# A decoder layer's last product: its base part in three fp32r passes, its end split by halves

## The chip, the cores and the metric

One Trainium2 chip, eight cores, each running the same program on one batch element. The time is the device time in microseconds of the slowest core. Engines: TensorE (PE), VectorE (DVE), ScalarE (ACT), GpSimd (POOL) and SyncE (SP), which here only issues loads.

## The reference, cut to what matters

```python
x = _layernorm(x + attention(x, ...))            # causal self-attention, 32 heads of 16
x = _layernorm(x + cross_attention(x, ctx, ...)) # 32 heads of 128, keys from ctx and x
# the feed-forward, and the last norm
gate_logits = jnp.einsum('bsd,ed->bse', x, gate_w)
weights, selected = jax.lax.top_k(gate_logits, K)          # K = 2 of E = 8
weights = jax.nn.softmax(weights, axis=2)
result = jnp.einsum('bsd,od->bso', x, base_w) + base_b
w_full = jnp.sum(jax.nn.one_hot(selected, E) * weights[..., None], axis=2)
low = jnp.einsum('bsd,erd->ebsr', x, lora_A)               # R = 16
lora_out = jnp.einsum('ebsr,eor,bse->bso', low, lora_B, w_full)
x = _layernorm(x + result + SCALING * lora_out)
```

Each core has 128 rows (T) of 512 columns (D), in f32.

## The kernel before

Every 128x512 block of the large weights is streamed in (`raw`, four buffers), and split into a high part (`wh`, fp32r, copied by ScalarE) and a low part (`wl`, the difference, by GpSimd in line 359). A product then takes three fp32r passes: high by high, high by low and low by high. A block has four pieces of 128x512, one for each chunk of the contraction. Blocks 2 to 17 are those of the cross attention's query and output weights. Block 18 (`BASE`) is the feed-forward's base weight, block 19 (`LORA`) holds the LoRA and gate weights. Block 18 isn't split: GpSimd adds the identity to it behind all pieces (lines 362 to 365, four additions of 128x128, so that the product also carries the residual), then makes the bias rows (lines 369 to 379, on three partitions).

The cross attention runs in 16 units (u = 0 to 15) of two heads. In unit u TensorE makes the scores of unit u+1, transposes the probabilities of u (line 385), makes output products of earlier units, and multiplies the probabilities with the values. ScalarE in unit u copies the transposed probabilities (`xpth`, the high part), takes the exponentials of unit u+1, and copies weight pieces (`weights_high`), of which none is left from unit 11 on. VectorE makes maxima, the low part `xptl`, the scaling `xp` (line 1114) of unit u+1 and the split of the outputs. Each engine works its list in the order written; a wait holds all that is behind it.

The tail comes after unit 15. The second norm's variance isn't applied to x2: the rows are only centred, transposed into `x2t` (first half copied by ScalarE, second by VectorE), and the deviation goes to where it is needed. TensorE makes the gate and LoRA-A product (line 743), the base product in f32 (line 750: four chunks by two halves of 256 columns, in the two banks `FFB`), with the transpose of `wlow` (line 748) ahead of the last chunk. `wlow` is the end of VectorE's chain over the gate: inverse deviation, top two, one-hot rows, softmax, weighted LoRA-A rows (line 1202). ScalarE copies the transposed `wlow` to `lw`; then come the LoRA product (line 756, both halves) and the bias product (line 761, both halves), with the deviation as its rows (`std_cols`, transposed and copied to `std_rows`). VectorE takes statistics of both halves (line 1039), makes the last norm's factors, and the two output halves are written and stored by SyncE and ScalarE.

Of the kernel before, what the change touches and what calls it, by code (L numbers as in the profile page):

```python
# [26 lines left out]
P = 128  # L27
# [53 lines left out]
def decoder(nc, x, xt_in, context, sa_wq, sa_wkv, sa_wo, stream, lora, base_b, table, out):  # L81
    with ExitStack() as ctx:
# [118 lines left out]
        x2t_copied = [sem(f"x2t_copied{a}") for a in range(2)]  # L201
        base_skip, bias_set = sem("base_skip"), sem("bias_set")
        std_set, std_ready, std_copied, spread_set = (sem(n) for n in ("std_set", "std_ready", "std_copied", "spread_set"))
        ag_ready, top_set, top_exp, wlow_set = (sem(n) for n in ("ag_ready", "top_set", "top_exp", "wlow_set"))
# [64 lines left out]
        POOL_PIECES = [(n, j) for n in (XK, XV) for j in range(C)]  # L269
        ACT_PIECES = [piece for piece in PIECES if piece not in POOL_PIECES]  # L270

        def piece_no(n, j):
# [54 lines left out]
        def _(pool):  # L327
# [22 lines left out]
            pool.tensor_tensor(cxl[:], cx_raw[:], cxh[:].bitcast(F32), ALU.subtract).then_inc(cx_split, 1)  # L350
            for n, j in PIECES:
                if (n, j) in POOL_PIECES:
                    if j < C // 2:
                        pool.wait_ge(first_keys_in if n == XK else first_values_in, 16)
                    else:
                        pool.wait_ge(raw_in[n], 16)
                    pool.tensor_copy(piece(wh, n, j), piece(raw, n, j)).then_inc(w_hi_pool, 1)
# [3 lines left out]

            pool.wait_ge(raw_in[BASE % RAWS], raw_count(BASE))
            for c in range(C):
                skip = base_rows(c)[:, c * P:(c + 1) * P]
                pool.tensor_tensor(skip, skip, ident[:], ALU.add).then_inc(base_skip, 1)

# [11 lines left out]
            pool.wait_ge(bias_set, 5)  # L378
            pool.tensor_tensor(bias_rows[:], bias[:], bias_lo[:], ALU.add).then_inc(bias_set, 1)

        @block.tensor
        def _(pe):
# [350 lines left out]
            pe.wait_ge(raw_in[LORA % RAWS], raw_count(LORA))  # L733
            pe.wait_ge(base_skip, C)
            warm_up(WARM_NORM, IDLE)
# [8 lines left out]
            mm.then_inc(ag_ready, 1)  # L744
            for c in range(C):
                if c == C - 1:
                    pe.wait_ge(wlow_set, 1)
                    pe.transpose(LWB[:, 0:T], wlow[:], ident[:]).then_inc(lw_ready, 1)
                for a in range(2):
                    pe.matmul(FFB[a][:, 0:D // 2], x2t[:, c, :], base_rows(c)[:, HALVES[a]], start=(c == 0), stop=False,  # L750
                              skip_group_check=True)
            pe.wait_ge(std_set, 1)
            pe.transpose(IDLE[0:BIAS_ROWS, 0:T], std_cols[:].bitcast(F32), ident[:]).then_inc(std_ready, 1)
            pe.wait_ge(lw_copied, 1)
            for a in range(2):
                pe.matmul(FFB[a][:, 0:D // 2], lw[:], lora_rows()[:, HALVES[a]], start=False, stop=False,
                          skip_group_check=True)
            pe.wait_ge(std_copied, 1)
            pe.wait_ge(bias_set, 6)
            for a in range(2):  # L760
                pe.matmul(FFB[a][:, 0:D // 2], std_rows[:], bias_rows[:, HALVES[a]], start=False, stop=True,
                          skip_group_check=True).then_inc(ff_ready, 1)

        @block.scalar
        def _(act):
# [5 lines left out]
            def weights_high(count):  # L771

                for _ in range(count):
# [3 lines left out]
                    if j == 0:  # L777
# [4 lines left out]
                        if n >= SPLITS:  # L782

                            act.wait_ge(*LAST_USE(n - SPLITS))
                    copy(piece(wh, n, j), piece(raw, n, j)).then_inc(w_hi, 1)

            def LAST_USE(n):
# [136 lines left out]
            for u in range(NU):  # L924
# [11 lines left out]
                weights_high(2)  # L936
                weights_high(2)
            bring_table(ACT.Sqrt)
            deviation(1)
            act.wait_ge(x2t_ready, 1)  # L940
            copy(x2t[:, 0:2, :], X2B[0][:, 0:2 * T].rearrange("p (c n) -> p c n", c=2)).then_inc(x2t_copied[0], 1)
            bring_table(ACT.Exp)
            act.wait_ge(top_set, 1)
# [322 lines left out]
```

## Time and profile before

| | |
|---|---|
| median of 3 runs | 138.24 us (138.09 to 138.65) |
| profiled execution, its own time | 139.37 us |
| its span, slowest core (core 2) | 137.6 us |
| spans of the eight cores | 134.4 to 137.6 us |
| busy: PE, DVE, ACT, POOL | 94%, 63%, 68%, 77% |
| chain that ended last | PE 88%, DVE 4%, DMA 4% |
| load of one block, issue to landing, median | 6.0 us |

Durations and starts are those of one profiled execution, from the start of that core's span. A start on one core can't be set against a start on another; distances on one core can. Matmul records overlap, so the distance between two starts is what one costs, not its duration.

### The profile page before, as it was taken

Reading aid. Unit: us, or ns where it says so; the run is one execution under the profiler, and the core shown is the slowest. Engines: PE = TensorE matmul, PEld = TensorE weight load, DVE = VectorE, ACT = ScalarE, POOL = GpSimd, SP = SyncE. Lnnn points to the kernel's source line nnn. Section 1 sums busy time; section 2 is a strip of 40 time slices with the busy share of each in tenths; the row PEclk is TensorE's granted clock in tenths of the full one; section 3 lists DMA queues with packets and bytes.
Section 4 is the critical chain, followed back from the end, with each engine's and each line's share of the span. In section 5 each row is a group of like instructions: output and inputs, shape, how many; then the busy total and the mean of one; then the engine's idle time right before and its main releaser. Section 6 shows DMA issues by size and latency. Waiting matters only on the chain.

```text
span 137.6 us, 2502 instructions; the slowest of 8 cores (134.4 to 137.6 us)
## 1 busy us (share of the span) xinstructions
PE 128.9 (94%) x846; PEld 105.0 (76%) x846; DVE 86.4 (63%) x209; ACT 93.5 (68%) x228; POOL 106.0 (77%) x109
## 2 busy tenths in 40 slices
PE   7499999999999999999999999999999999999940
PEld 1287866676878889898899899988999888865820
DVE  0007798764622456877867777788878978437752
ACT  4002697995787899999788886999985444325251
POOL 7000799799999999999999999999999999800000
PEclk9959999999999999999999999999999999999998
DMA  3868999998854864664675584594575000000002
GB/s 100 183 168 209 279 292 208 423 319 281 302 155 162 295 202 145 267 214 136 260 255 141 219 283 110 219 300 143 198 280 164 0 0 0 0 5 0 0 0 76
DMA packets 5682, 24.06 MB, mean 175 GB/s; under 512 B 675, under 2 KB 1955, under 8 KB 3366
## 3 DMA queue, kind: packets, MB, share of 16 engines
q1 hardware_dynamic: 5526, 23.77, 54.0%
q8 instruction: 7, 0.11, 0.4%
q10 hardware_dynamic: 144, 0.13, 0.3%
q14 instruction: 5, 0.04, 0.1%
HBM read 23.64 MB, written 0.26 MB: 174 GB/s over the span
## 4 chain that ended last, share of the span: by engine, by line
PE 88%; DVE 4%; DMA 4%; issue 1%; ACT 1%; SPq 0%; DVEq 0%
PE bank L394 57%; PE bank L385 12%; DMA wq<-in_wq 4%; PE bank L418 3%; PE bank L496 3%; PE bank L750 3%; PE bank L474 2%; PE bank L523 2%; PE bank L442 1%; DVE stats L1039 1%; PE bank L463 1%; PE bank L743 1%; DVE share_of L1030 1%; PE bank L426 1%; PE bank L435 1%
## 5 line engine op out<-in xcount | busy, mean ns | idle before, releaser
L359 POOL TENSOR_TENSOR wl<-raw,wh 128x512 fp32r<-128x512 f32 x72 | 90.2, 1307 | 0.6
L769 ACT ACTIVATE wh<-raw 128x512 fp32r<-128x512 f32 x64 | 35.5, 632 | 0.5 <-PE bank L394 0.5
L769 ACT ACTIVATE xpth<-bank 128x512 fp32r<-128x512 f32 x16 | 9.6, 600 | 13.2 <-PE bank L385 13.2
L394 PE MATMUL bank<-wh,xtl 128*128 128x512 f32 x40 | 17.0, 426 | 0.0
L394 PE MATMUL bank<-wh,xth 128*128 128x512 f32 x40 | 15.8, 394 | 0.0
L394 PE MATMUL bank<-wl,xth 128*128 128x512 f32 x40 | 15.7, 394 | 0.0
L1114 DVE TENSOR_SCALAR xp<-bank,xsum 128x256 f32<-128x256 f32 x32 | 14.0, 480 | 0.6
L857 ACT ACTIVATE bank<-bank,xmax 128x256 f32<-128x256 f32 x32 | 14.3, 449 | 0.0
L970 DVE TENSOR_TENSOR xptl<-bank,xpth 128x512 fp32r<-128x512 f32 x16 | 11.0, 687 | 4.5 <-ACT xpth L769 4.4
L1105 DVE TENSOR_REDUCE xmax<-bank 128x2 f32<-128x512 f32 x16 | 11.0, 686 | 3.7 <-PE bank L394 3.7
L394 PE MATMUL bank<-wl,xoh 128*128 128x512 f32 x32 | 13.0, 408 | 0.0
L394 PE MATMUL bank<-wh,xoh 128*128 128x512 f32 x32 | 12.5, 391 | 0.0
L1126 DVE CAST xoh<-bank 128x256 fp32r<-128x256 f32 x16 | 6.8, 424 | 6.7 <-PE bank L394 6.5
L394 PE MATMUL bank<-wh,xol 128*128 128x512 f32 x32 | 10.5, 390 | 0.0
L385 PE MATMUL bank<-ident,xp 128*128 128x128 f32 x64 | 9.6, 273 | 0.0
L394 PE MATMUL bank<-kh,xql 128*128 128x256 f32 x32 | 9.5, 297 | 0.0
L348 POOL CAST cxh<-cx_raw 128x512 fp32r<-128x512 f32 x1 | 0.6, 610 | 11.1 <-DMA cx_raw<-in_context 11.1
L394 PE MATMUL bank<-kh,xqh 128*128 128x256 f32 x32 | 9.1, 284 | 0.0
L394 PE MATMUL bank<-kl,xqh 128*128 128x256 f32 x32 | 9.0, 283 | 0.0
L803 ACT ACTIVATE probs<-bank,smax 128x128 f32<-128x128 f32 x32 | 8.9, 377 | 0.1
L394 PEld LDWEIGHTS bank<-wh,xth 128*128 128x128 f32 x40 | 7.5, 188 | 1.8
L394 PEld LDWEIGHTS bank<-wl,xth 128*128 128x128 f32 x40 | 7.6, 189 | 1.1
(154 smaller groups left out, 288.1 us busy)
## 6 DMA issues: line engine op xcount, KB each, us to landing
raw<-in_stream SPq DMA_DIRECT2D x17, 1024.0 KB, 6.0
raw<-in_stream SPq DMA_DIRECT2D x4, 512.0 KB, 11.3
wq<-in_wq SPq DMA_DIRECT2D x4, 256.0 KB, 4.9
wo<-in_wo SPq DMA_DIRECT2D x1, 1024.0 KB, 11.7
raw<-in_lora SPq DMA_DIRECT2D x1, 528.0 KB, 3.5
wkv<-in_wkv SPq DMA_DIRECT2D x2, 256.0 KB, 5.6
xt<-in_xt SPq DMA_DIRECT2D x1, 256.0 KB, 3.1
cx_raw<-in_context SPq DMA_DIRECT2D x1, 256.0 KB, 5.5
```

The lines of the kernel that those rows point to most:

```text
L359: pool.tensor_tensor(piece(wl, n, j), piece(raw, n, j), piece(wh, n, j).bitcast(F32), ALU.subtract).then_inc(w_split, 1)
L385: last = pe.transpose(dst[:, j * P:(j + 1) * P], s, ident[:])
L394: mm = pe.matmul(o, l, r, start=(first and i == 0), stop=(last and i == len(ops) - 1), skip_group_check=True)
L418: mm = pe.matmul(QB[a][:, 0:D // 2], xt[:, c, :], wq[:, a, c, :], start=(c == 0), stop=(c == C - 1), skip_group_check=True)
L496: mm = pe.matmul(o[quad * QUAD:(quad + 1) * QUAD, 0:T], stationary(w, (1 - e) * HD), pt[:, w % 4, i, :], start=(e == 0), stop=(e == 1), sk ...
L769: return act.activation(o, i, ACT.Copy, scale=scale)
L803: last = act.activation(probs[:, g % 2, i, :], SC[g % len(SC)][:, i * T:(i + 1) * T], ACT.Exp, bias=smax[:, g % len(SC), i:i + 1])
L857: last = act.activation(s, s, ACT.Exp, bias=xmax[:, u % 2, j:j + 1], accum_out=xsum[:, u % 2, 0, j:j + 1])
L970: return dve.tensor_tensor(o, whole, high.bitcast(F32), ALU.subtract)
L1105: dve.tensor_reduce(xmax[:, u % 2, :], XS[u % 2][:, :].rearrange("p (j k) -> p j k", j=2), AX_X, ALU.max, negate=True).then_inc(xmax_set, 1)
L1114: last = dve.tensor_scalar(xp[:, u % 2, j, :], XS[u % 2][:, j * KEYS:(j + 1) * KEYS], xsum[:, u % 2, 1, j:j + 1], None, ALU.mult)
L1126: dve.tensor_copy(xoh[:, u % OUT_SLOTS], XO[:, 0:2 * T]).then_inc(xo_hi, 1)
```

## The change

The base block is split like the others: ScalarE copies its high part in units 12 and 13, two pieces in each, into `wh[0]`, after waiting for the identity's additions (`base_skip`); GpSimd makes its low part behind the pieces of block 17, and the four additions move from behind block 17's pieces to ahead of them. The base product has 24 passes of 256 columns: 16 with the high part of x2 (by the low and high weights), then 8 with the low part of x2 by the high weights. x2's high part is copied by ScalarE (first half, from the PSUM bank) and GpSimd (second half, from `x2t`); both low parts are GpSimd's, behind its bias rows. The LoRA and bias products of half 0 now come before those of half 1.

```diff
+        BASE_SLOT = BASE % SPLITS
@@ gpsimd
             for n, j in PIECES:
+                if (n, j) == (BASE - 1, 0):
+                    pool.wait_ge(raw_in[BASE % RAWS], raw_count(BASE))
+                    for c in range(C):
+                        skip = base_rows(c)[:, c * P:(c + 1) * P]
+                        pool.tensor_tensor(skip, skip, ident[:], ALU.add).then_inc(base_skip, 1)
...
-            pool.wait_ge(raw_in[BASE % RAWS], raw_count(BASE))
             for c in range(C):
-                skip = base_rows(c)[:, c * P:(c + 1) * P]
-                pool.tensor_tensor(skip, skip, ident[:], ALU.add).then_inc(base_skip, 1)
+                pool.wait_ge(base_hi, c + 1)
+                pool.tensor_tensor(wl[BASE_SLOT][:, c, :], base_rows(c), wh[BASE_SLOT][:, c, :].bitcast(F32),
+                                   ALU.subtract).then_inc(base_split, 1)
...
+            pool.wait_ge(x2t_copied[1], 1)
+            pool.tensor_copy(xth[:, 2:4, :], x2t[:, 2:4, :]).then_inc(x2_hi[1], 1)
+            for a in range(2):
+                s = slice(2 * a, 2 * a + 2)
+                pool.wait_ge(x2_hi[a], 1)
+                pool.tensor_tensor(xtl[:, s, :], x2t[:, s, :], xth[:, s, :].bitcast(F32), ALU.subtract)\
+                    .then_inc(x2_split[a], 1)
@@ tensor
-            pe.wait_ge(base_skip, C)
+            pe.wait_ge(base_split, C)
...
             for c in range(C):
+                if c % 2 == 0:
+                    pe.wait_ge(x2_hi[c // 2], 1)
+                for a in range(2):
+                    run(FFB[a][:, 0:D // 2], [(xth[:, c, :], wl[BASE_SLOT][:, c, HALVES[a]]),
+                                              (xth[:, c, :], wh[BASE_SLOT][:, c, HALVES[a]])], c == 0, False)
+            for c in range(C):
+                if c % 2 == 0:
+                    pe.wait_ge(x2_split[c // 2], 1)
                 if c == C - 1:
                     pe.wait_ge(wlow_set, 1)
                     pe.transpose(LWB[:, 0:T], wlow[:], ident[:]).then_inc(lw_ready, 1)
                 for a in range(2):
-                    pe.matmul(FFB[a][:, 0:D // 2], x2t[:, c, :], base_rows(c)[:, HALVES[a]], start=(c == 0), stop=False,
-                              skip_group_check=True)
+                    run(FFB[a][:, 0:D // 2], [(xtl[:, c, :], wh[BASE_SLOT][:, c, HALVES[a]])], False, False)
...
             for a in range(2):
                 pe.matmul(FFB[a][:, 0:D // 2], lw[:], lora_rows()[:, HALVES[a]], start=False, stop=False,
                           skip_group_check=True)
-            pe.wait_ge(std_copied, 1)
-            pe.wait_ge(bias_set, 6)
-            for a in range(2):
+                if a == 0:
+                    pe.wait_ge(std_copied, 1)
+                    pe.wait_ge(bias_set, 6)
                 pe.matmul(FFB[a][:, 0:D // 2], std_rows[:], bias_rows[:, HALVES[a]], start=False, stop=True,
                           skip_group_check=True).then_inc(ff_ready, 1)
@@ scalar
+            def base_high(first):
+                act.wait_ge(base_skip, C)
+                if first == 0:
+                    act.wait_ge(*LAST_USE(BASE - SPLITS))
+                for c in range(first, first + 2):
+                    copy(wh[BASE_SLOT][:, c, :], base_rows(c)).then_inc(base_hi, 1)
...
                 weights_high(2)
                 weights_high(2)
+                if u in (NU - 4, NU - 3):
+                    base_high((u - (NU - 4)) * 2)
...
             copy(x2t[:, 0:2, :], X2B[0][:, 0:2 * T].rearrange("p (c n) -> p c n", c=2)).then_inc(x2t_copied[0], 1)
+            copy(xth[:, 0:2, :], X2B[0][:, 0:2 * T].rearrange("p (c n) -> p c n", c=2)).then_inc(x2_hi[0], 1)
             bring_table(ACT.Exp)
```

## Rows read from the trace of the kernel before

**Rows 1.** The spans of the cores, us, and the granted TensorE clock: two of eight.

```profile
core 0: 136.2 us, clock 0.991
...
core 2: 137.6 us, clock 0.985
```

**Rows 2.** The chain that ended last, core 2: start us, us, what.

```profile
127.21 2.59 PE bank L750 x12
...
129.91 0.87 PE bank L750 x4
```

**Rows 3.** Timeline of the tail, core 2: start us, us, engine, line, operation, count [idle before].

```profile
125.58 0.38 ACT L769 ACTIVATE x2t<-bank 128x256 f32<-128x256 f32 x1 [0.72 <-PE bank L385]
125.97 0.42 DVE L1187 COPY x2t<-bank 128x256 f32<-128x256 f32 x1 [0.53 <-PE bank L385]
...
127.05 2.75 PE L750 MATMUL bank<-raw,x2t 128*128 128x256 f32 x12
...
127.77 0.30 ACT L944 ACTIVATE share<-share,rms 128x1 f32<-128x1 f32 x1 [0.29 <-DVE share L1191]
...
129.05 0.35 DVE L1202 SCALAR_TENSOR_TENSOR wlow<-bank,share,gates 128x128 f32<-128x128 f32 x1
...
129.64 0.27 PE L748 MATMUL bank<-ident,wlow 128*128 128x128 f32 x1
...
129.82 0.21 DVE L1080 TENSOR_SCALAR std_cols<-spread,std_cols 128x1 fp32r<-128x1 f32 x1
129.95 0.28 ACT L769 ACTIVATE lw<-bank 128x128 f32<-128x128 f32 x1 [1.88 <-PE bank L748]
...
130.72 1.03 PE L756 MATMUL bank<-raw,lw 128*128 128x256 f32 x4
...
131.68 0.50 PE L761 MATMUL bank<-bias_rows,std_rows 3*128 3x256 f32 x2
132.10 0.76 DVE L1039 BATCH_NORM_STATS2 stats<-bank 128x6 f32<-128x256 f32 x2 [2.07 <-PE bank L761]
```

**Rows 4.** Timeline of core 2, TensorE, unit 13: fp32r passes of 256 columns.

```profile
109.34 0.28 PE L394 MATMUL bank<-kh,xql 128*128 128x256 f32 x1
...
109.94 0.28 PE L394 MATMUL bank<-kh,xqh 128*128 128x256 f32 x1
```

**Rows 5.** Timeline of core 0, GpSimd, from 108.4 us.

```profile
108.47 5.09 POOL L359 TENSOR_TENSOR wl<-raw,wh 128x512 fp32r<-128x512 f32 x4
113.45 1.77 POOL L365 TENSOR_TENSOR raw<-raw,ident 128x128 f32<-128x128 f32 x4
...
119.41 1.27 POOL L379 TENSOR_TENSOR bias_rows<-bias,bias_lo 3x512 fp32r<-3x512 f32 x1
```

**Rows 6.** Durations in ns, min/median/max, first and last start: VectorE L1053, GpSimd L348.

```profile
L1053 DVE TENSOR_SCALAR rms<-rms x3: 213/215/215, 33.9 to 133.6; 128x1 f32<-128x1 f32 x3
...
L348 POOL CAST cxh<-cx_raw x1: 610/610/610, 14.4 to 14.4; 128x512 fp32r<-128x512 f32 x1
```

**Rows 7.** Timeline of core 0, SyncE: the last loads.

```profile
83.60 15.32 SPq L316 DMA_DIRECT2D raw<-in_stream  x4
```

**Rows 8.** Timeline of core 0, ScalarE, units 11 to 13.

```profile
99.37 2.20 ACT L769 ACTIVATE wh<-raw 128x512 fp32r<-128x512 f32 x4 [0.50 <-PE bank L394]
...
109.50 0.60 ACT L769 ACTIVATE xpth<-bank 128x512 fp32r<-128x512 f32 x1 [2.44 <-PE bank L385]
```

**Rows 9.** Timeline of core 0, all engines, units 13 and 14.

```profile
111.24 0.88 DVE L1114 TENSOR_SCALAR xp<-bank,xsum 128x256 f32<-128x256 f32 x2
111.38 0.28 PE L394 MATMUL bank<-xpth,vl 128*128 128x256 f32 x1
...
112.81 0.60 PE L385 MATMUL bank<-ident,xp 128*128 128x128 f32 x4
```

**Rows 10.** Timeline of core 2, ScalarE and GpSimd, the same places.

```profile
110.69 0.60 ACT L769 ACTIVATE xpth<-bank 128x512 fp32r<-128x512 f32 x1 [2.44 <-PE bank L385]
...
112.56 1.75 POOL L365 TENSOR_TENSOR raw<-raw,ident 128x128 f32<-128x128 f32 x4
```

More of the change, by code:

```diff
@@ L202, in decoder @@
         base_skip, bias_set = sem("base_skip"), sem("bias_set")
+        base_hi, base_split = sem("base_hi"), sem("base_split")
+        x2_hi = [sem(f"x2_hi{a}") for a in range(2)]
+        x2_split = [sem(f"x2_split{a}") for a in range(2)]
         std_set, std_ready, std_copied, spread_set = (sem(n) for n in ("std_set", "std_ready", "std_copied", "spread_set"))
```

## The prediction, made before the changed kernel ran

> **What bounds the kernel now.** I read the spans of the cores first. They differ by more than this change can move: core 2 is the slowest, core 0 is 1.4 us shorter [rows 1]. The change has two ends far apart, so I then read the chain of waits and the timeline of the tail on core 2. Until the last product the chain is TensorE almost without a gap. In the tail it still runs through TensorE: base product, LoRA product, bias product, and only then VectorE's two statistics, back to back at 132.10 [rows 2, 3]. From there to the end nothing is touched. Beside it VectorE's gate chain ends with wlow at 129.05 + 0.35 = 129.40, 0.24 us before the transpose that reads it begins (129.64), because TensorE is still busy with 12 of the 16 base records [rows 3]. So two chains are nearly equal up to 129.6, and behind it TensorE alone is late: lw lies ready at 129.95 + 0.28 = 130.23, the LoRA product starts at 130.72. Last I read how far GpSimd stands behind TensorE in the last units of the cross attention, on two cores, since the change makes ScalarE wait there.
>
> **Part 1, the base product.** A 256 column f32 product is two records. Twelve records take 2.59 us in the chain, 0.216 each [rows 2]. An fp32r pass of the same width follows the one before by (109.94 - 109.34)/5 = 0.12 us [rows 4]. Ahead of the wlow transpose there were 12 records (2.59 us), now 16 high and 6 low passes, 22 x 0.12 = 2.64 us. That is no gain: the transpose comes at 129.69 in place of 129.64. Behind it stood 4 records (0.87 us), now 2 passes, 0.24 us. So 0.6 us of TensorE time is saved just where VectorE's chain is over, but the LoRA product also waits for lw, whose copy moves with the transpose to 130.00 to 130.28. The std transpose (std_cols ready at 129.82 + 0.21 = 130.03 [rows 3]) fits ahead of that. LoRA then starts at about 130.33, not 130.72: 0.39 gained.
>
> The row shows 0.12 us. The Trainium skill, "TensorE: Matmul & The Clock Gate", section "Back-to-back issue gap", gives for an isolated gap at full clock N/2.4 + 2.5 ns, an estimate of 0.109 us for 256 columns. By it the 22 passes would take 2.40 us, the transpose could go at about 129.49 and the gain would be 0.2 us larger.
>
> **Part 2, half by half.** From the first LoRA record to the second bias pass it takes 131.68 + 0.50 - 0.28 - 130.72 = 1.18 us [rows 3]. The same six stand there after the change, in another order, so the second bias pass starts at 130.33 + 1.18 = 131.51. The statistics started 132.10 - 131.68 = 0.42 us behind a bias pass, so the second half's start at 131.93 and last 0.76/2 = 0.38: end 132.31, before 132.86. The first half's lie ahead of it, at about 131.2 to 131.6. The bias pass of the first half now waits for std_rows behind only one LoRA half (130.33 + 0.43 = 130.76). The std transpose is done about 130.4, and a copy as long as lw's 0.28 brings std_rows at 130.7. Just in time. Queued behind this wait is the second LoRA half, so any lateness counts in full; I bound it at 0 to 0.3. Tail gain: 0.55 us, bounds 0.2 and 0.75.
>
> **Part 3, the parts of x2.** ScalarE makes one more copy of 128x256 ahead of its table load; at most the 0.38 us of the same copy [rows 3]. The exponential of the gate sat idle 0.29 for VectorE, so it comes 0 to 0.09 us late, and VectorE does three small operations before it reads it. I take 0. GpSimd starts when x2t is complete, 125.97 + 0.42 = 126.39, with a cast of 128x256, which is under the 0.61 of the 128x512 cast, about 0.35, and two subtractions at half of the 1.25 that 512 columns take [rows 3, 5, 6]: high part at 126.8, low parts at 127.4 and 128.1. TensorE wants them after 8, 16 and 20 passes from 127.05: at 128.0, 129.0 and 129.5. Covered by 1.2 us or more. If width made no difference to GpSimd, they would be ready at 127.0, 128.3 and 129.6, and the last would be late by 0.1.
>
> **Part 4, the base block's split, and the new wait.** GpSimd gets four additions of the identity moved in front of block 17, and four more subtractions behind it, and only then the bias rows. On core 0 it starts the additions now at 113.45; the four pieces of block 17 before that start at 108.47, 1.25 us each. There the moved additions start, and they end 1.77 later, at 110.24 [rows 5]. The block is there by then: its load is issued by 98.9, 9.5 us ahead [rows 7]. ScalarE comes to base_high in unit 12, and its next work is the high copy of unit 13, which starts at 109.50 after 2.44 us of idleness [rows 8]. Now it stands there until 110.28, then copies two pieces at 0.53 each (2.20 for four), and takes unit 13 at about 111.3: 1.8 us late. Queued behind it are that copy, unit 14's exponentials and so VectorE's scaling of unit 14, which ended at 111.24 + 0.88 = 112.12, 0.69 us before TensorE's transpose at 112.81 [rows 9]. The copy itself has 1.28 us of cover before the value product at 111.38 counted from its end at 110.10. So the scaling decides: TensorE loses 1.8 - 0.65 = 1.15 us on core 0. The second pair of copies falls into the next idle time and is free.
>
> On core 2 the additions stand at 112.56 and unit 13's copy at 110.69: a lag of 1.87 us against 3.95 on core 0 [rows 5, 8, 10]. The moved additions end at 112.56 - 5.0 + 1.75 = 109.3, the copies at 110.4, before 110.69. No loss. In general the loss is lag - 2.8 us. Of the eight cores, core 0 has the largest lag together with cores 1 and 6, core 2 the smallest. On core 0 the pieces of block 17 end at 113.45 + 1.7 = 115.1, and are read only behind the transposes of unit 15, a whole unit behind 112.81; the base low parts end at 120.1, some 5 us before x2's transposes; the bias rows end now at 119.41 + 1.27 = 120.68 and move by those 5.0 us to 125.7 [rows 5]. x2t is complete on core 2 at 15.7 us from unit 13's high copy (126.39 - 110.69), so on core 0 at 125.2, with the loss at 126.3. Covered on both cores, with least on core 0 (0.6 us).
>
> **The sum.** Core 2: 137.6 - 0.55 = 137.05. Core 0: 136.2 + 1.15 - 0.55 = 136.8. The profiled execution took 139.37 us, 1.77 around its span, so that execution would take 138.8. But it is 1.1 us above the median of 138.24, which stands for a slowest span of 136.5, nearer to core 0 than to core 2. There the time is set by whichever is later: a core slow by its first loads (136.5 - 0.55 = 135.9) or one whose GpSimd is late (core 0's 136.8). An execution with calmer loads would have a GpSimd somewhat less late than core 0's, so I take 136.6, and with 1.77 around it 138.4 us.
>
> **Rivals.** (a) The cover holds on the core that counts, as on core 2, and only the tail gain is seen: 138.24 - 0.55 = 137.7, from 137.4 to 137.9. For it: core 2, the slowest profiled, has no loss. Against: seven cores of eight have a larger lag. (b) Slower: the wait for base_skip hits the slowest core itself. It loses lag - 2.8 and gains 0.2 to 0.55; from a lag of about 3.4 us it is a loss, and with core 0's 3.95 on a core of 136.5 the time is 138.24 + 1.15 - 0.55 = 138.84, with the small gain 139.2. For it: core 0 is both the second slowest and the one with the largest lag. (c) GpSimd's new work beside the gate chain stretches VectorE's operations. The Newton steps of the chain take 213, 215 and 215 ns, one of them beside a working GpSimd at 33.9, two beside an idle one [rows 6], so the price is 0 by that row. If the chain's last 2 us took 10% more it would be 0.2, time 138.6. The Trainium skill, "GPSIMD Engine Reference", section "Specifications", says that contention comes with VectorE instructions that have two SBUF inputs or use both ports; the x2 parts would meet two such operations of a few elements. (d) The fp32r passes don't run at 0.12 when they alternate between two banks, but at the records' 0.216: 22 of them take 4.75 us, 2.1 more, time 140.5. The rows of 256 columns speak against it.
>
> **Chances.** A measurement of this kernel can tell about 0.5% (0.7 us) from no change. Forecast, loss by the wait about equal to the tail gain: 138.4, own range 137.9 to 138.9, chance 0.50. (a) 0.28, (b) 0.16, (c) 0.04, (d) 0.02. Faster by over 0.5% (below 137.55) is about half of (a) with a little of the forecast's low end: 0.18. Slower (above 138.93) is two thirds of (b), (d) and the forecast's upper end: 0.22. Same: 0.60. Range: 137.4 to 139.0; the low end takes in (a), the high end most of (b).
>
> **What would show it.** Part 1: 24 passes 0.12 us apart, two of them behind the wlow transpose, and the transpose within 0.1 of its distance from the gate product. Part 2: the two statistics apart, the first waiting for a bias pass and the second for another, ending about 0.55 us earlier counted from x2t. Part 4: on cores with a large lag ScalarE idle in unit 12 for the additions, its copy of unit 13 late by up to 1.8 us, and a gap of TensorE ahead of the transpose of unit 14; none on a core with a lag under 2.8. I am wrong if no core shows that gap, if GpSimd's x2 parts are what TensorE waits for, or if the slowest core is one without the gap.

## The result, and the profile after

The changed kernel takes 139.58 us, median of 14 runs, and the kernel before 138.74 in 14 runs beside it. The ratio is 1.006, with a 95% interval of 1.003 to 1.0089: slower by about 0.8 us. The forecast was 138.4, and its upper end 139.0. The three runs shown ahead (138.24) had been at the low side of the kernel before, so that 0.5 us of the distance in microseconds is theirs; by ratio the forecast was "the same", and the result is "slower". In four of the experiments (the three edits mended together, GpSimd's first low part ahead of its cast, four subtractions, the bias product as f32) the granted clock of four cores was 0.90 to 0.95, in the kernel before too, so no times are given for them, only tails, which these cores share with the others.

| | before | after |
|---|---|---|
| profiled execution, its own time | 139.37 us | 138.88 us |
| its slowest span | 137.6 us (core 2) | 137.1 us (core 5) |
| median core's span, median over the runs | 136.0 us (runs of it beside the experiments) | 136.9 us |
| start of unit 12's high copy to unit 14's | 7.9 us on all cores | 7.9 to 9.2 us |
| start of VectorE's x2t copy to wlow | 3.08 us | 3.60 us |
| ... to the LoRA product | 4.75 us | 4.75 us |
| ... to ScalarE's last output operation | 8.50 us | 8.73 us |

The last three rows are the same within 0.01 us on all eight cores of an execution, so they tell far smaller differences apart than a time does. All distances in the tail are given from that same point, the start of VectorE's copy into x2t.

The span of the slowest core after, which answers to [rows 1]:

```profile
core 5: 137.1 us, clock 0.995
```

The one profiled execution of after is shorter than that of before, whose core 2 had lost time ahead of unit 0. The median core, over all runs, is 0.9 us longer.

**Units 12 to 14 of core 1**, the timeline of ScalarE (start us, us, operation, idle before and its releaser). It answers to [rows 8]:

```profile
104.08 0.60 ACT L794 ACTIVATE xpth<-bank 128x512 fp32r<-128x512 f32 x1 [0.55 <-PE bank L403]
...
108.84 1.15 ACT L794 ACTIVATE wh<-raw 128x512 fp32r<-128x512 f32 x2 [3.25 <-POOL raw L361]
109.90 0.58 ACT L794 ACTIVATE xpth<-bank 128x512 fp32r<-128x512 f32 x1
...
113.25 0.60 ACT L794 ACTIVATE xpth<-bank 128x512 fp32r<-128x512 f32 x1 [0.82 <-PE bank L403]
```

The same stretch on GpSimd, answering to [rows 5]:

```profile
107.05 1.76 POOL L361 TENSOR_TENSOR raw<-raw,ident 128x128 f32<-128x128 f32 x4
```

And TensorE's weight queue, answering to [rows 9]:

```profile
110.53 0.19 PEld L412 LDWEIGHTS bank<-xpth,vl 128*128 128x128 f32 x1 [0.89 <-ACT xpth L794]
...
111.26 0.30 PEld L412 LDWEIGHTS bank<-xptl,vh 128*128 128x128 f32 x2 [0.19 <-DVE xptl L1006]
...
112.55 0.42 PEld L403 LDWEIGHTS bank<-ident,xp 128*128 128x128 f32 x4 [0.29 <-DVE xp L1150]
```

ScalarE stands 3.25 us in front of the base block's first copy until GpSimd's fourth addition is done (107.05 + 1.76 = 108.81). Its high copy of unit 13 starts at 109.90, 5.82 behind that of unit 12, not 3.94. TensorE then waits in three places, the last of them the transpose of unit 14, which waits for VectorE's scaling.

**The tail of core 5**, the slowest, answering to [rows 3] and [rows 4]:

```profile
125.38 0.42 DVE L1223 COPY x2t<-bank 128x256 f32<-128x256 f32 x1 [0.53 <-PE bank L403]
...
125.87 0.40 POOL L392 CAST xth<-x2t 128x256 fp32r<-128x256 f32 x1 [0.80 <-DVE x2t L1223]
...
126.22 1.42 POOL L396 TENSOR_TENSOR xtl<-x2t,xth 128x256 fp32r<-128x256 f32 x2
...
126.57 0.28 PE L412 MATMUL bank<-wh,xth 128*128 128x256 f32 x1
...
126.98 0.68 DVE L1227 TENSOR_TENSOR share<-top 128x1 f32<-128x1 f32 x1
...
128.21 0.28 PE L412 MATMUL bank<-wh,xth 128*128 128x256 f32 x1
...
128.97 0.35 DVE L1238 SCALAR_TENSOR_TENSOR wlow<-bank,share,gates 128x128 f32<-128x128 f32 x1
...
129.37 0.33 PE L774 MATMUL bank<-ident,wlow 128*128 128x128 f32 x1 [0.19 <-DVE wlow L1238]
...
129.46 0.48 PE L412 MATMUL bank<-wh,xtl 128*128 128x256 f32 x2
...
130.12 0.65 PE L781 MATMUL bank<-raw,lw 128*128 128x256 f32 x2
...
130.70 0.18 PEld L786 LDWEIGHTS bank<-bias_rows,std_rows 3*128 3x128 f32 x1 [0.33 <-ACT std_rows L794]
...
131.01 0.30 PEld L781 LDWEIGHTS bank<-raw,lw 128*128 128x128 f32 x2
...
131.12 0.43 DVE L1075 BATCH_NORM_STATS2 stats<-bank 128x6 f32<-128x256 f32 x1 [1.16 <-PE bank L786]
131.64 0.18 PEld L786 LDWEIGHTS bank<-bias_rows,std_rows 3*128 3x128 f32 x1 [0.33 <-issue]
...
132.05 0.43 DVE L1075 BATCH_NORM_STATS2 stats<-bank 128x6 f32<-128x256 f32 x1 [0.51 <-PE bank L786]
...
134.10 0.56 ACT L990 ACTIVATE y<-bank,shift,rms 128x256 f32<-128x256 f32 x1 [0.98 <-DVE shift L1245]
```

The fp32r passes follow one another 0.117 us apart, (128.21 - 126.57)/14, and two of them stand behind the wlow transpose. But VectorE's difference of the two top logits, 0.16 us long before, takes 0.68, from 126.98 to 127.66, and GpSimd's second subtraction ends at 126.22 + 1.42 = 127.64. From the first LoRA record to the second bias load it is now 1.52 us. The weight queue is idle for 0.33 us ahead of each bias load, the first time for std_rows, and the second LoRA half starts 0.31 us behind the bias load in front of it. Idle time of this queue isn't all lost. In the kernel before it was idle for as long ahead of its first bias load, on core 2:

```profile
131.68 0.29 PEld L761 LDWEIGHTS bank<-bias_rows,std_rows 3*128 3x128 f32 x2 [0.33 <-issue]
```

The bias product starts with this load, 0.31 us behind the last LoRA record (131.37), and LoRA records come 0.22 apart: what is lost there is 0.09 us. GpSimd's own parts of x2 are ready in time: TensorE waits for none of them.

### The profile page after: what moved, and what is told of

It reads as the page before. It is cut to its first block, busy times and chain, and to the rows that moved or that the text cites. A ratio compares the mean times of both kernels' runs of the same rounds, so it can differ in the third digit from the quotient of the medians.

```text
span 137.1 us, 2531 instructions; the slowest of 8 cores (135.2 to 137.1 us)
## 1 busy us (share of the span) xinstructions
PE 129.1 (94%) x854; PEld 104.3 (76%) x854; DVE 86.8 (63%) x209; ACT 96.1 (70%) x233; POOL 112.8 (82%) x116
## 4 chain that ended last, share of the span: by engine, by line
POOL 61%; DMA 14%; PE 9%; DVE 6%; SPq 3%; ACT 2%; issue 2%; ACTq 0%
POOL wl L369 59%; DMA raw<-in_stream 10%; PE bank L412 6%; DMA wkv<-in_wkv 4%; POOL wh L367 2%; PE bank L403 1%; POOL raw L361 1%; DVE stats L1075 1%; PE bank L781 1%; ACT bank L890 1%; PE bank L746 1%; SPq L289 1%; DVE share L1227 0%; ACT wh L794 0%; PE bank L786 0%
## 5 line engine op out<-in xcount | busy, mean ns | idle before, releaser
L794 ACT ACTIVATE wh<-raw 128x512 fp32r<-128x512 f32 x68 | 37.8, 631 | 4.2 <-POOL raw L361 2.4
L412 PE MATMUL bank<-wh,xtl 128*128 128x512 f32 (+1 forms) x48 | 18.4, 404 | 0.0
L412 PE MATMUL bank<-wl,xth 128*128 128x512 f32 (+1 forms) x48 | 17.8, 377 | 0.0
L412 PE MATMUL bank<-wh,xth 128*128 128x512 f32 (+1 forms) x48 | 17.7, 375 | 0.0
L412 PEld LDWEIGHTS bank<-wh,xth 128*128 128x128 f32 x48 | 9.0, 188 | 1.8
L412 PEld LDWEIGHTS bank<-wl,xth 128*128 128x128 f32 x48 | 9.1, 189 | 1.1
L412 PEld LDWEIGHTS bank<-wh,xtl 128*128 128x128 f32 x48 | 8.7, 190 | 1.1
```

Of the source, the lines that this page charges most:

```text
L412: mm = pe.matmul(o, l, r, start=(first and i == 0), stop=(last and i == len(ops) - 1), skip_group_check=True)
L794: return act.activation(o, i, ACT.Copy, scale=scale)
```

## The experiments

Each ratio is to the kernel before, run beside the experiment on the same chip.

### The base copies one unit later

```diff
-                if u in (NU - 4, NU - 3):
-                    base_high((u - (NU - 4)) * 2)
+                if u in (NU - 3, NU - 2):
+                    base_high((u - (NU - 3)) * 2)
```

> The changed kernel with ScalarE's base copies in units 13 and 14 in place of 12 and 13. Theory W (the wait for the moved additions costs time): ScalarE never stands in front of unit 13's high copy, and the distance from the start of unit 12's high copy to that of unit 14's is 7.9 us on every core, as in the kernel before; in the changed kernel it is 7.9 to 9.2 with 0.3 to 0.4 us of loss on two of its three slowest cores and 1.1 to 1.3 on two others. The time falls by about 0.5 us against the changed kernel, to a ratio of about 1.002 with the kernel before. Rival T (all of the loss is in the tail): the distance may change, the time stays at a ratio of 1.006.

Measured: ratio 1.0006 (0.9975 to 1.0037), 138.95 us. Units 12 to 14 take 7.88 to 7.90 us on all eight cores. ScalarE on core 0:

```profile
104.73 0.60 ACT L794 ACTIVATE xpth<-bank 128x512 fp32r<-128x512 f32 x1 [0.55 <-PE bank L403]
...
108.67 0.60 ACT L794 ACTIVATE xpth<-bank 128x512 fp32r<-128x512 f32 x1 [2.44 <-PE bank L403]
...
112.62 0.60 ACT L794 ACTIVATE xpth<-bank 128x512 fp32r<-128x512 f32 x1 [1.40 <-PE bank L403]
```

The high copies are again 3.94 us apart, and ScalarE is idle ahead of each, for TensorE. So by the middle values most of the loss, 0.5% of 0.6%, was the wait for the moved additions; the two intervals overlap, so that the time alone doesn't settle the share. The median core says the same: 136.2 us against 136.9 in the changed kernel and 136.0 before, which leaves the 0.2 us of the tail. So do the traces: over the eight cores, units 12 to 14 lost 0.43 us on average in the changed kernel, 0.64 and 0.54 in two kernels below that keep the early copies ("One SBUF input in place of two", "Half by half undone"), and nothing here.

This kernel showed something else. On two of its cores, where GpSimd comes later out of its bias rows, the difference of the logits is longer still, and the last output operation comes at 9.05 and 9.06, not 8.73. Core 0:

```profile
125.12 1.43 POOL L396 TENSOR_TENSOR xtl<-x2t,xth 128x256 fp32r<-128x256 f32 x2
...
125.56 1.00 DVE L1227 TENSOR_TENSOR share<-top 128x1 f32<-128x1 f32 x1
```

It starts 0.44 us behind the start of the subtractions, where on core 5 of the changed kernel it was 0.76, and takes 1.00 us; its end, 126.56, is again that of the second subtraction, 126.55. The first subtraction was over at about 125.84, half of the 1.43 us, so here the difference began beside the first and was held through the second as well. On core 3 it began beside the first too, and ended 0.13 us behind the first's end: there the cast of the indices, next but one in VectorE's list, was held through the second.

### One SBUF input in place of two

```diff
-            dve.tensor_tensor(share[:, 0:1], top[:, 1:2], top[:, 0:1], ALU.subtract).then_inc(top_set, 1)
+            dve.tensor_scalar(share[:, 0:1], top[:, 1:2], top[:, 0:1], None, ALU.subtract).then_inc(top_set, 1)
```

> The changed kernel, with VectorE's difference of the two top gate logits (128x1, 0.68 us beside GpSimd's low parts of x2, 0.16 before) as a tensor_scalar with the second logit as its per-partition scalar, so that it has one SBUF tensor input and not two. Theory C (VectorE's operation with two SBUF inputs is held until GpSimd's subtraction is over): the operation takes 0.2 us, wlow starts 3.1 us behind the start of VectorE's x2t copy (3.6 in the changed kernel, 3.08 before), and the last output operation of ScalarE starts 8.2 us behind it (8.72; 8.50 before). Rival S (any VectorE operation beside GpSimd's is slow): the 0.5 us shows up in this or the next operation and the distances stay. Time: 0.5 us under the changed kernel by C, unchanged by S.

Measured: ratio 1.0037 (1.0009 to 1.0064). Core 4:

```profile
126.17 0.42 DVE L1223 COPY x2t<-bank 128x256 f32<-128x256 f32 x1 [0.53 <-PE bank L403]
...
127.02 1.43 POOL L396 TENSOR_TENSOR xtl<-x2t,xth 128x256 fp32r<-128x256 f32 x2
...
127.78 0.21 DVE L1227 TENSOR_SCALAR share<-top 128x1 f32<-128x1 f32 x1
...
128.18 0.29 DVE L1229 CAST topf<-topi 128x2 f32<-128x2 uint32 x1
...
129.43 0.35 DVE L1238 SCALAR_TENSOR_TENSOR wlow<-bank,share,gates 128x128 f32<-128x128 f32 x1
...
130.58 0.65 PE L781 MATMUL bank<-raw,lw 128*128 128x256 f32 x2
```

The difference takes 0.21 us beside the same subtraction, wlow comes at 3.26, the LoRA product at 4.41 and the last output operation at 8.39, 0.34 less than in the changed kernel. Not all of the 0.52 us came back. 0.05 is the other form, and the cast of the indices, SBUF to SBUF, is now longer than its 0.17 and ends at 128.47, where the subtractions end at 128.45. So the 8.2 of the expectation isn't reached. In time the edit gives 0.2% by the middle values, which isn't clear of the noise.

### Half by half, alone

```diff
             for a in range(2):
                 pe.matmul(FFB[a][:, 0:D // 2], lw[:], lora_rows()[:, HALVES[a]], ...)
-            pe.wait_ge(std_copied, 1)
-            pe.wait_ge(bias_set, 6)
-            for a in range(2):
+                if a == 0:
+                    pe.wait_ge(std_copied, 1)
+                    pe.wait_ge(bias_set, 6)
                 pe.matmul(FFB[a][:, 0:D // 2], std_rows[:], bias_rows[:, HALVES[a]], ...)
```

This is an edit of the kernel before.

> The kernel before with the LoRA and bias products of half 0 ahead of those of half 1, and nothing else. The forecast's step (six products in another order take the same 1.18 us from the first to the last, the statistics of half 0 come out of the way): second bias pass 5.93 us behind the start of VectorE's x2t copy as before, last output operation at 8.12 in place of 8.50, time 0.4 us down. Rival H (each change between the f32 LoRA product and the fp32r bias product costs TensorE about 0.3 us, as in the changed kernel, where 1.52 us lie between the first LoRA record and the second bias pass): last output operation at 8.5, time unchanged.

Measured: the last output operation at 8.68, 0.18 later than before; second bias pass at 6.22 (5.93 before); ratio 0.9998 (0.9973 to 1.0024). TensorE's weight queue on core 4:

```profile
129.54 0.18 PEld L761 LDWEIGHTS bank<-bias_rows,std_rows 3*128 3x128 f32 x1 [0.33 <-ACT std_rows L769]
129.85 0.30 PEld L756 LDWEIGHTS bank<-raw,lw 128*128 128x128 f32 x2
130.48 0.18 PEld L761 LDWEIGHTS bank<-bias_rows,std_rows 3*128 3x128 f32 x1 [0.33 <-issue]
```

The forecast's step falls: the order alone costs 0.18 us. (The 8.12 of the expectation gives the step more than the prediction did. By the prediction's own times the last statistics end 0.42 + 0.38 = 0.80 us behind the start of the second bias pass, and ended 132.86 - 131.90 = 0.96 behind it before: a gain of 0.16, so 8.34.) VectorE gets its first statistics 0.43 us earlier and its second at 6.63, where before both were over at 6.89 and now at 7.06.

### Half by half undone

The changed kernel with the removed lines of the diff above restored.

> The changed kernel with the LoRA product of both halves ahead of the bias product of both, as before. Rival H (alternation costs about 0.34 us and gives 0.38 minus 0.05 back, and the wait for std_rows costs 0.15 more): last output operation 8.5 us behind the start of VectorE's x2t copy, 0.2 us less than the 8.72 of the changed kernel. The forecast's step (order costs nothing): 9.1 us, 0.4 more. The mid-kernel wait stays as it is in both. Time against the changed kernel: 0.2 us down by H, 0.4 up by the forecast.

Measured: 8.56, 0.17 less than the changed kernel; ratio 1.0027 (0.9995 to 1.0058). Both ways of asking give the same 0.17 to 0.18 us. (The 9.1 of the expectation has the same 0.38 in it; with 0.16 it is 8.89, and missed as well.)

### What makes the gaps: the type

The kernel before, half by half, with the bias product read as f32 (`.bitcast(F32)` on both operands).

> The kernel before with the products half by half, and the bias product read as f32 and not as fp32r. In the run with the halves alone TensorE's weight queue stood 0.33 us ahead of each bias pass and 0.31 ahead of the second LoRA half. If the change of type from f32 to fp32r costs that, the gaps vanish, the second bias product starts about 0.6 us earlier than without this edit and takes 0.2 us longer, and the last output operation is at 8.68 - 0.4 = 8.3 us behind the start of the x2t copy. If it is the stationary operand of 3 rows, or the wait itself, the gaps stay and it is at 8.7 or later.

TensorE's weight queue on core 4, the second LoRA half and the second bias product:

```profile
131.20 0.30 PEld L756 LDWEIGHTS bank<-raw,lw 128*128 128x128 f32 x2 [0.33 <-issue]
...
131.83 0.29 PEld L761 LDWEIGHTS bank<-bias_rows,std_rows 3*128 3x128 f32 x2 [0.33 <-issue]
```

The first of these loads is 0.33 us behind a bias product, the second 0.33 behind a LoRA product, now all f32. The gaps stay, and with twice the records the last output operation comes at 9.30. The type is not the cause.

### What makes the gaps: the rows

```diff
-                pe.matmul(FFB[a][:, 0:D // 2], std_rows[:], bias_rows[:, HALVES[a]], ...)
+                pe.matmul(FFB[a][:, 0:D // 2], xth[:, 0, :], wh[0][:, 0, HALVES[a]], ...)
```

This is against "Half by half, alone". It changes the rows of both operands, and its result leaves the bias out.

> The kernel before, half by half, with another fp32r product of the same width in place of the bias product: a stationary operand of 128 rows from x1's high part and not the 3 rows of the deviations. It leaves the bias out of the result and adds a product that does not belong there. If the 0.33 us gaps between LoRA and bias products come from the change between 128 and 3 rows in the array, they vanish, the second pass starts 0.6 us sooner and the last output operation is at about 8.1 us behind the start of the x2t copy (8.68). If they come from something else (the wait, the accumulation's end, the read semaphore), they stay and it is at 8.6 to 8.7.

Weight queue and statistics of core 4:

```profile
129.87 0.19 PEld L761 LDWEIGHTS bank<-wh,xth 128*128 128x128 f32 x1 [0.32 <-ACT std_rows L769]
...
129.98 0.31 PEld L756 LDWEIGHTS bank<-raw,lw 128*128 128x128 f32 x2
...
130.29 0.98 DVE L1039 BATCH_NORM_STATS2 stats<-bank 128x6 f32<-128x256 f32 x2 [1.63 <-PE bank L761]
130.31 0.19 PEld L761 LDWEIGHTS bank<-wh,xth 128*128 128x128 f32 x1
```

Ahead of the second LoRA half and of the second pass nothing is left of the gaps: 0.11 us from load to load where it was 0.31, and no idle time ahead of the load at 130.31. From one pass's load to the other's it is 0.44 us (129.87 to 130.31), where it was 0.94 (129.54 to 130.48): the way back and the way there cost 0.5 us together. The last output operation is at 8.29, not 8.1, because the second half is now ready before VectorE is through with the first: its two statistics (0.98 us from start to end) are what is late next. What is left ahead of the first pass is the wait for std_rows; the pass comes at the same 5.27 as with 3 rows, so the change of rows adds nothing there. So the other two gaps belong to the change between operands of 128 rows and of 3. Why a change of rows costs time isn't shown.

### GpSimd's parts of x2, alone

```diff
             pool.tensor_tensor(bias_rows[:], bias[:], bias_lo[:], ALU.add).then_inc(bias_set, 1)
...
+            pool.wait_ge(x2t_copied[1], 1)
+            pool.tensor_copy(xth[:, 2:4, :], x2t[:, 2:4, :]).then_inc(unused_hi, 1)
...
+            for a in range(2):
+                s = slice(2 * a, 2 * a + 2)
+                pool.tensor_tensor(xtl[:, s, :], x2t[:, s, :], xth[:, 2:4, :].bitcast(F32), ALU.subtract).then_inc(unused_lo, 1)
```

An edit of the kernel before; the results aren't read.

> The kernel before with GpSimd's three operations on x2 added behind its bias rows (the cast and both subtractions, whose results nothing reads), and nothing else: f32 base product, VectorE's two-input difference as before. Theory C: the difference is held until the end of the second subtraction, about 0.65 us in place of 0.16, and wlow starts 3.6 us behind the start of the x2t copy in place of 3.08; TensorE had 0.2 us in hand there, so the last output operation moves from 8.50 to about 8.75. Rival (the stretch comes from the fp32r passes, ScalarE's second copy or the new semaphores, not from GpSimd): 0.16, 3.08 and 8.50 as before.

Measured: wlow at 3.43, the last output operation at 8.73. Core 3:

```profile
124.97 0.42 DVE L1196 COPY x2t<-bank 128x256 f32<-128x256 f32 x1 [0.53 <-PE bank L394]
...
126.01 1.41 POOL L388 TENSOR_TENSOR xtl<-x2t,xth 128x256 fp32r<-128x256 f32 x2
...
126.57 0.18 DVE L1200 TENSOR_TENSOR share<-top 128x1 f32<-128x1 f32 x1
...
126.94 0.51 DVE L1202 CAST topf<-topi 128x2 f32<-128x2 uint32 x1
```

The size at the end is as expected, 0.23 us, with nothing of the new base product in the kernel. (That it equals the 0.23 us between 8.73 and 8.50 is chance: in the changed kernel the hold uses up what the shorter base product gains, and the 0.23 us come with the order of the products.) But another operation pays. The difference starts at 126.57, inside GpSimd's first subtraction (which ends after half of 1.41, at 126.72), and isn't held beyond that; the cast starts in the second and ends at 127.45, the subtraction at 127.42. The expectation of 0.65 us for the difference missed: which operation is held depends on where it falls.

### Four subtractions in place of two

```diff
-            for a in range(2):
-                s = slice(2 * a, 2 * a + 2)
-                pool.wait_ge(x2_hi[a], 1)
-                pool.tensor_tensor(xtl[:, s, :], x2t[:, s, :], xth[:, s, :].bitcast(F32), ALU.subtract)\
-                    .then_inc(x2_split[a], 1)
+            for c in range(C):
+                pool.wait_ge(x2_hi[c // 2], 1)
+                pool.tensor_tensor(xtl[:, c, :], x2t[:, c, :], xth[:, c, :].bitcast(F32), ALU.subtract)\
+                    .then_inc(x2_split[c // 2], 1)
...
-                    pe.wait_ge(x2_split[c // 2], 1)
+                    pe.wait_ge(x2_split[c // 2], 2)
```

> The changed kernel with GpSimd's low parts of x2 in four subtractions of 128x128 and not two of 128x256. In the changed kernel VectorE's two-input difference ends within 0.02 us of the end of GpSimd's second subtraction, whether it started 0.7 or 1.0 us ahead of it. If it is held until the instruction that GpSimd is in ends, it is over within 0.2 to 0.45 us here, one 128x128 subtraction's length. If it is held until GpSimd has no more work in line, it ends with the fourth subtraction and takes 0.7 us or longer.

Core 1:

```profile
130.91 1.72 POOL L395 TENSOR_TENSOR xtl<-x2t,xth 128x128 fp32r<-128x128 f32 x4
...
131.68 0.16 DVE L1226 TENSOR_TENSOR share<-top 128x1 f32<-128x1 f32 x1
...
132.03 0.21 DVE L1228 CAST topf<-topi 128x2 f32<-128x2 uint32 x1
...
132.27 0.52 DVE L1230 TENSOR_SCALAR gates<-consts,topf 128x8 f32<-128x8 f32 x2
```

With GpSimd's steps 0.43 us long the difference takes 0.16, the cast 0.21, and only the pair of comparisons (0.36 before) is stretched by 0.16. wlow comes at 3.27, the last output operation at 8.40. So an operation isn't held until GpSimd is idle: the difference and the cast were let go while subtractions were still to come. With shorter instructions 0.33 of the 0.52 us are gone. That it is always let go at the end of the instruction in progress isn't so either: with the later copies, core 0's difference was held through the end of one subtraction and the whole next. What decides between the two isn't shown.

### The three edits mended together

This is the changed kernel with the base copies later, the one-input difference, and the old order of LoRA and bias.

> The changed kernel with three of its edits mended: ScalarE's base copies in units 13 and 14, the one-input difference of the top logits, and the LoRA product of both halves ahead of the bias product. If the three costs are separate and add: unit distances of 7.9 us on every core, last output operation 8.73 - 0.34 - 0.17 = 8.2 us behind the start of VectorE's x2t copy, against 8.50 in the kernel before, and a time 0.3 us under it, ratio 0.998. Rival (what is mended in one place is lost in the next wait): 8.4 or more, ratio 1.000 or above.

Measured: the last output operation at 8.21 to 8.22 on seven cores, 7.9 us for the units on all: the three costs add (8.73 - 0.34 - 0.17 = 8.22). The eighth, core 6, has 8.69:

```profile
125.08 1.26 POOL L389 TENSOR_TENSOR bias_rows<-bias,bias_lo 3x512 fp32r<-3x512 f32 x1
...
125.33 0.42 DVE L1223 COPY x2t<-bank 128x256 f32<-128x256 f32 x1 [0.53 <-PE bank L403]
...
126.65 1.42 POOL L396 TENSOR_TENSOR xtl<-x2t,xth 128x256 fp32r<-128x256 f32 x2
...
127.34 0.76 DVE L1229 CAST topf<-topi 128x2 f32<-128x2 uint32 x1
```

There GpSimd leaves its bias rows at 126.34, 0.6 us behind x2t's completion, its subtractions end at 128.07, and the cast is held until 128.10.

### GpSimd's first low part ahead of its cast

```diff
-            pool.wait_ge(x2t_copied[1], 1)
-            pool.tensor_copy(xth[:, 2:4, :], x2t[:, 2:4, :]).then_inc(x2_hi[1], 1)
             for a in range(2):
+                if a == 1:
+                    pool.wait_ge(x2t_copied[1], 1)
+                    pool.tensor_copy(xth[:, 2:4, :], x2t[:, 2:4, :]).then_inc(x2_hi[1], 1)
                 s = slice(2 * a, 2 * a + 2)
+                pool.wait_ge(x2t_copied[a], 1)
...
```

> The kernel with the three mended edits, and GpSimd making the low part of x2's first half before the high part of its second, so that it is done 0.2 us or more earlier. Theory C, that VectorE's cast of the top indices (SBUF to SBUF, 0.29 us beside GpSimd's subtraction, 0.17 without) is also held until GpSimd is through: the cast takes 0.17 to 0.2, wlow starts 3.1 us behind the start of the x2t copy (3.26), the last output operation 8.05 to 8.1 behind it, ratio 0.997. Rival: the cast stays at 0.29, 8.2, ratio 0.998.

The expectation was missed: the cast of the indices takes 0.38 us, wlow comes at 3.34 and the last output operation at 8.30 on most cores, 0.08 later than without the edit. GpSimd's second subtraction now stands alone over the cast, from 131.59 to 132.32 on core 1, and the cast ends at 132.35.

### The three edits mended, once more

> The kernel with the three mended edits once more, to have its time against the kernel before where all eight cores run at the full granted clock. By the sum of the three costs: last output operation 8.2 us behind the start of VectorE's x2t copy (8.50 before) on the cores whose GpSimd is done with the bias rows when x2t is complete, 8.4 to 8.7 on a core where it is not, no loss in units 12 to 14, ratio 0.998. Rival (what is mended is lost elsewhere, or the slowest core is always one with a late GpSimd): ratio 1.000 to 1.002.

Measured: ratio 0.9994 (0.9956 to 1.0031), so not to be told from the kernel before in time. The median core is 0.3 us shorter (135.65 against 135.95), as much as the tail says. Four cores have 8.20 to 8.22, the others 8.33, 8.35, 8.61 and 8.67. Core 7, the last of these:

```profile
124.90 1.46 POOL L396 TENSOR_TENSOR xtl<-x2t,xth 128x256 fp32r<-128x256 f32 x2
...
125.81 0.72 DVE L1231 TENSOR_SCALAR gates<-consts,topf 128x8 f32<-128x8 f32 x2
```

GpSimd is so late here that the pair of comparisons behind the cast meets the second subtraction, and takes 0.72 us in place of 0.36. These are tensor_scalar operations with one SBUF tensor of 8 columns, so the form of an operation alone doesn't keep it from being held.

### Two bias operations on ScalarE

This is the kernel with the three edits mended; GpSimd's cast of the bias and its product with the kept rows go to ScalarE.

```diff
...
+                if u == NU - 2:
+                    act.wait_ge(bias_in, 16 * BIAS_ROWS)
+                    act.wait_ge(kept_set, 1)
+                    copy(bias_hi[:], bias[:]).then_inc(bias_high, 1)
+                    act.wait_ge(bias_high, 1)
+                    act.activation(bias_kept[:], bias_hi[:].bitcast(F32), ACT.Identity, scale=kept[:]).then_inc(bias_high, 1)
...
```

> The kernel with the three mended edits, and two of GpSimd's six bias operations (the cast, 0.60 us, and the product with the kept rows, 1.03) made by ScalarE in the idle time of unit 14, the third (0.18) at the start. GpSimd is then free 1.8 us earlier. In the run before, the last output operation lies 8.20 to 8.22 us behind the start of the x2t copy on four cores, and 8.33 to 8.67 on the four whose GpSimd came late out of its bias rows, so that VectorE's cast of the top indices was held longer. If lateness is all there is to it: 8.2 on all eight cores, the median core 0.1 us shorter, ratio 0.998. Rival (GpSimd's earlier work meets other VectorE operations, or the time is set by the cores that were not late): 8.2 on all, time as before, ratio 0.999 to 1.000.

Measured: 8.20 or 8.21 on all eight cores. So lateness of GpSimd was all there was to the spread. The ratio is 0.9968 with an interval of 0.9929 to 1.0007, the median core 135.5 us against 136.0. The tail is 0.3 us shorter than in the kernel before, and shorter on every core; that the kernel as a whole is faster is likely, but its interval still touches 1.

## Why the prediction missed

**The wait in unit 12 (part 4): right, with its size.** By the forecast TensorE loses the lag less 2.8 us, the lag being that of GpSimd's old additions behind unit 13's copy. In the changed kernel's profile core 1 has a lag of 107.05 + 5.0 - (104.08 + 3.95) = 4.02 and lost 1.28 us between units 12 and 14; core 5 has 3.15 and lost 0.40; core 6 has 2.56 and lost nothing. On all eight cores the rule gives the loss within 0.06 us. The late copy, the late exponentials and the late scaling follow in the order given, with TensorE's transpose of unit 14 the last to wait. Taking the wait away gave back 0.5% of the time by the middle values. This is rival (b)'s mechanism. It had a chance of 0.16 for deciding the result, and it was the larger part of it; but the tail gain of 0.2 to 0.55 us that (b) set against it didn't come.

**Part 1: the size right, its use lost.** Passes come 0.117 us apart (0.12 forecast). The isolated gap of 0.109 us in the Trainium skill, "TensorE: Matmul & The Clock Gate", section "Back-to-back issue gap", isn't reached here, and the row was the better price. But the LoRA product starts at 4.75 as before, not 0.39 earlier, because wlow came 0.52 late. With the hold mostly out of the way it starts at 4.40, 0.35 earlier.

**Part 2: wrong.** "The same six stand there after the change, in another order", and so the same 1.18 us: it is 1.52. In the kernel before the row of the bias product came with a gap of 0.33 us ahead of its load; I had taken it into the 1.18 as if it belonged to a place and not to each change. Half by half has three such changes in place of one; the first is covered by the wait for std_rows, and the other two cost 0.5 us together. (From the first LoRA record to the second pass it is 0.99 us with 128 rows throughout, 1.18 in the old order and 1.47 half by half alone, so 0.2 us of it was in the old order already.) Statistics apart cost 0.43 us and not 0.38. By the prediction's times the step gives 0.16 us of the 0.55; it costs 0.17.

**Part 3 and rival (c): wrong, and the rows were the wrong ones.** I priced GpSimd beside VectorE's chain at 0 by the Newton step of [rows 6], which has one SBUF tensor and a scalar. It holds wlow up by 0.52 us. In five cases an operation on one or two columns ended within 0.03 us of the end of a GpSimd subtraction: the difference on core 5 of the changed kernel and on core 0 with later copies, the cast on core 4 with one input, on core 6 with all three edits and on core 3 with the parts alone. The Trainium skill, "GPSIMD Engine Reference", section "Specifications", names the two kinds that contend with GpSimd, VectorE instructions with two SBUF inputs and those in a two-port mode. I had cited it and then set it aside, since the two operations have few elements. The trace agrees with the page, and shows that the price is not the operation's size: it is the time to the end of a GpSimd instruction, the one in progress or, on core 0 with later copies, the next, and it was up to 0.84 us here (1.00 in place of 0.16). The Trainium skill, "Advanced Engine Details and Errata", section "Mode Summary", says that GpSimd's instructions and VectorE's two-port ones will block each other. The cast from SBUF to SBUF, with 0.76 us in place of 0.17, and the comparisons, with 0.72 in place of 0.36, look like this other kind; no run here shows the mode that they run in.

**The sum.** Forecast for the tail: -0.55 us. The LoRA product not earlier, +0.39; the gaps, +0.34; the statistics, +0.05: together +0.23, which is what the rows show (8.73 against 8.50). The forecast then set the tail's gain against the wait's loss, and there was no gain to set against it. The rest of the 0.8 us, 0.6, is about what the wait costs: 0.5% by the middle values, 0.43 us on the average core of the one profile, 0.40 on its slowest core. The sum had charged the wait with 136.6 - 136.5 + 0.55 = 0.65 us, so it is the tail that it had wrong, by 0.78.

## What to carry to other kernels

Before GpSimd work is put beside a chain of small VectorE operations, list which of these have two SBUF tensor inputs or go from SBUF to SBUF on more than one column (here a cast of 2 and comparisons of 8): each may cost the rest of a GpSimd instruction or, once here, the next one too, whatever its own size. On a single column a per-partition scalar in place of the second tensor avoided it. A gap that a trace shows once between two kinds of products should be charged once for each change between the kinds, so an order that alternates them must be costed change by change, by the distances between starts and not by the idle time of the weight queue. And a wait on another engine's moved work should be placed by the core where that engine is latest, since the lag between engines differed here by 2 us between cores of one chip.

## What the runs showed that I had not expected

- A VectorE operation on a single column took 0.67 to 1.00 us beside a GpSimd subtraction, 0.21 with one input less and 0.16 with shorter GpSimd instructions at the same place.
- TensorE's weight queue stands idle for 0.33 us ahead of a stationary operand of 3 rows that follows one of 128, as fp32r and as f32 alike, and with fp32r loses 0.2 us on the way back (load to load 0.31 us, and 0.11 where both have 128 rows). Between an f32 and an fp32r operand of 128 rows nothing is lost.
